# A decoder layer on 8 cores: a third layer's weights prepared later, z and the own tokens first, and a seam in two halves

**Profiler page.** One profiled execution on the slowest core, in us unless ns is written; L12 is line 12 of the kernel. 1 busy time (PEld: TensorE's weight loads), 2 busy tenths in 40 slices (PEclk: granted clock), 3 DMA queues, 4 the chain that ended last, 5 costly groups with the idle time before them and its releaser, 6 DMA issues.

```text
span 83.4 us, 1467 instructions; the slowest of 8 cores (82.9 to 83.4 us)
## 1 busy us (share of the span) xinstructions
PE 75.3 (90%) x530; PEld 55.4 (66%) x530; DVE 57.9 (69%) x161; ACT 34.6 (42%) x80; POOL 39.3 (47%) x63
## 2 busy tenths in 40 slices
PE   3989968999998999999999999986999969989970
PEld 3979835297463566675764447875998959976830
DVE  1196689579999989999989767056263545977530
ACT  6002536388577898755274404300110014372520
POOL 2033172198989849999999972220000020500300
PEclk9999999999999999999999999999999999999999
DMA  0979999999960000000000000000000000000001
GB/s 5 277 155 258 309 302 330 283 370 336 329 247 28 8 0 0 4 0 0 0 4 0 0 0 0 8 0 0 0 0 0 0 0 8 0 0 0 0 0 63
DMA packets 3319, 6.93 MB, mean 83 GB/s; under 512 B 496, under 2 KB 1520, under 8 KB 3184
## 3 DMA queue, kind: packets, MB, share of 16 engines
q1 hardware_dynamic: 3312, 6.84, 26.6%
HBM read 6.71 MB, written 0.13 MB: 82 GB/s over the span
## 4 chain that ended last, share of the span: by engine, by line
PE 50%; POOL 13%; DVE 11%; DMA 10%; SPq 7%; issue 4%; ACT 0%; DVEq 0%; ACTq 0%; POOLq 0%
DMA rows<-in_packed 10%; PE PS L365 9%; SPq L257 7%; PE PS L448 7%; PE PS L464 5%; POOL v_half L785 5%; PE PS L534 5%; PE PS L341 4%; PE PS L540 4%; PE PS L518 2%; PE PS L473 2%; PE PS L419 2%; PE PS L432 2%; POOL v_part L774 2%; POOL w_v L799 1%
## 5 line engine op out<-in xcount | busy, mean ns | idle before, releaser
L931 DVE SCALAR_TENSOR_TENSOR xc<-PS,small,xc 128x446 f32<-128x446 f32 (+2 forms) x30 | 19.1, 672 | 1.7 <-ACT xc L595 1.4
L341 PE MATMUL PS<-before_own 128*128 128x128 f32 x122 | 17.9, 299 | 1.7 <-DVE before_own L878 1.3
L341 PEld LDWEIGHTS PS<-before_own 128*128 128x128 f32 x122 | 16.8, 213 | 2.3 <-DVE before_own L878 1.3
L365 PE MATMUL PS<-hT,w_x 128*128 128x448 f32 x36 | 15.3, 547 | 0.0
L365 PEld LDWEIGHTS PS<-hT,w_x 128*128 128x128 f32 x36 | 6.3, 190 | 4.5 <-issue 4.0
L633 ACT ACTIVATE xc<-xc 128x448 f32<-128x448 f32 x10 | 5.6, 584 | 6.0 <-DVE xc L931 6.0
L595 ACT ACTIVATE xc<-PS,small 128x448 f32<-128x448 f32 x10 | 6.3, 630 | 2.8 <-PE PS L365 1.6
L762 POOL TENSOR_TENSOR rs<-ve,mhalf 128x2 f32<-128x2 f32 x4 | 3.0, 742 | 8.1 <-DVE ve L889 8.1
L838 POOL TENSOR_TENSOR src<-xsd,ex_slot 128x512 f32<-128x512 f32 x6 | 6.3, 1081 | 0.0
L884 DVE BATCH_NORM_STATS2 st<-x_all 128x6 f32<-128x256 f32 x8 | 3.0, 418 | 4.0 <-DMA x_all<-in_packed 3.8
L983 DVE TENSOR_TENSOR past_src<-PS,w_past 128x512 f32<-128x512 f32 x8 | 5.4, 681 | 0.3 <-PE PS L464 0.3
(11 more groups left out here) (167 smaller groups left out, 137.6 us busy)
## 6 DMA issues: line engine op xcount, KB each, us to landing
x_all<-in_packed SPq DMA_DIRECT2D x4, 256.0 KB, 4.9
experts_w<-in_packed SPq DMA_DIRECT2D x1, 1024.0 KB, 12.6
w_x<-in_packed SPq DMA_DIRECT2D x1, 640.0 KB, 8.5
w_z<-in_packed SPq DMA_DIRECT2D x1, 512.0 KB, 8.3
w_out_sb<-in_packed SPq DMA_DIRECT2D x1, 512.0 KB, 9.2
w_qk<-in_packed SPq DMA_DIRECT2D x1, 512.0 KB, 11.7
cb_m<-in_packed SPq DMA_DIRECT2D x1, 448.0 KB, 9.3
rows<-in_packed SPq DMA_DIRECT2D x1, 288.0 KB, 8.6
```

The lines of the kernel that those rows point to most:

```text
L341: pe.matmul(PS[:, WARM_BANK, 0:P], before_own[:, :], before_own[:, :], start=True, stop=True)
L365: mm = pe.matmul(unit_psum(n), w_x[:, M_AT[m], kd, :], hT[:, kd, 2 * pair:2 * pair + 2, 0:PAST], start=(kd == 0), stop=(kd == KD - 1))
L931: dve.scalar_tensor_tensor(mine[:, :, tap:], unit_psum(n)[:, :, 0:PAST - tap], conv_w[:, m, HALO - tap:TAPS - tap], mine[:, :, tap:], ALU. ...
```

**Starting point.**

- median of 3 runs: 85.86 us (85.85 to 86.0)
- the profiled execution: its time; its span: 85.26 us; 83.4 us (cores 82.9 to 83.4)
- granted TensorE clock: 0.995 to 1.0 on all cores
- busy: PE; DVE; ACT; POOL: 75.3; 57.9; 34.6; 39.3 us
- last add of the first layer's output channels: ends at 51.90 us
- transposes' wait for `w_heads` (TensorE, at 26.78 us): 0.3 us
- past products, TensorE, two groups of 8 at 128x32: 0.87 us each
- idle of GpSimd ahead of the third norm's power (L862): 10.3 us

**Reference program.**

```python
x = x + _L0_attn_ref(_layernorm(x))     # B=4, L=256, D=256
x = x + _L0_xattn_ref(_layernorm(x), itok, ctx, ctx, ctx)
x = x + _L0_ffn_ref(_layernorm(x), ...)

# _L0_attn_ref: HID=512, H=64 heads of 8 channels, N=128
zxbcdt = x @ W_in.T                     # z 512, xBC 512+128+128, dt 64
xBC = _causal_conv_silu(xBC, conv_w)    # 4 taps
a = softplus(dt_raw + dt_bias) * -exp(A_log)
CB = einsum('bcihn,bcjhn->bcijh', Cc, Bc)
M = CB * exp(masked cumulative differences of a) * dt
y = einsum('bcijh,bcjhp->bcihp', M, xs) + (carried state) + D * xs
yz = y * silu(z)
yn = yz * rsqrt(mean(yz * yz) + EPS) * norm_w
out = yn @ W_out.T

# _L0_ffn_ref
v = x @ Wv
logits = einsum('bhld,hdr->bhlr', v, router_w)   # 16 heads of 16 channels, 2 routes
o = ...                                          # then centred and scaled by head
```

**Patch.** On GpSimd the preparation of the third layer's weights goes from the front of its program to behind the second norm's power, and the expert masks go ahead of the product of the past weights. On TensorE z, the transposes of the own tokens and their product of B and C go ahead of unit 5; z has a PSUM bank of its own, so it waits for `ex_sb` and not for the own taps. ScalarE follows that order. The past products are made by token: for each of the four sequences the own C is stationary (32 columns) and 224 past tokens move, then ScalarE copies and two transposes turn the result. Level 0 and level 1 each go ahead of one more tile of past tokens on TensorE, and the weighing follows on VectorE. The seam is cut into channels 0 to 255 and 256 to 511, where it was 384 and 128. The first three places of the diff (two new semaphores and the tile `cb_rows`) are left out, as is the body of the preparation, which is moved and not altered.

```diff
@@ -205,12 +207,14 @@
         DT_BANK = UNIT_BANKS[2]
-        LEVEL_BANKS = (1, 5, 1)
-        SEAM_BANKS = (1, 2)
+        Z_BANK = 1
+        LEVEL_BANKS = (5, 1, 1)
+        SEAM_BANKS = (7, 2)
+        HALF_HID = HID // 2
         TOK_BANKS = (4, 0)
-        YZT_BANKS = (6, 0)
-        VAR_BANKS = (4, 6)
-        WARM_BANK = UNIT_BANKS[1]
+        YZT_BANKS = (5, 0)
+        VAR_BANKS = (4, 7)
+        WARM_BANK = UNIT_BANKS[0]
         OWN_TILE = B * (OWN + HALO)
         def own_psum(m):
@@ -235,10 +239,10 @@
             return ap.rearrange("p (b t) -> p b t", b=B)
-        def past_psum(c, b, n=1):
-            at = B * H + (c * B + b) * OWN
-            return PS[0:ROWS[c], 3, at:at + n * OWN]
+        def past_psum(c):
+            at = B * H + c * P
+            return PS[0:ROWS[c], 3, at:at + P]
         def tok_psum(n, c):
@@ -412,34 +416,27 @@
             past_weights()
-            pe.wait_ge(in_z, 16)
-            pe.wait_ge(hT_own_ready, B)
-            pe.wait_ge(own_taps, HALO * MX)
-            for kd in range(KD):
-                mm = pe.matmul(PS[:, 5, :], hT_own[:, kd, :], w_z[:, kd, :], start=(kd == 0), stop=(kd == KD - 1))
-            mm.then_inc(z_ps, 1)
-            past_channels(5)
-            def past_products(pair):
-                pe.wait_ge(xc_ready, pair * (MZ + 1) + 1)
-                if pair:
-                    pe.wait_ge(cb_past_sb, C)
-                else:
-                    pe.wait_ge(cb_own_sb, 1)
-                for b in range(2 * pair, 2 * pair + 2):
-                    for c in range(C):
-                        mm = pe.matmul(past_psum(c, b), xc[:, MB, b, c * P:c * P + ROWS[c]],
-                                       xc_own[:, MC, b * OWN:(b + 1) * OWN], start=True, stop=True)
+            def past_products():
+                pe.wait_ge(xc_ready, MZ + 2)
+                pe.wait_ge(cb_own_sb, 1)
+                for b in range(B):
+                    mm = pe.matmul(PS[b * OWN:(b + 1) * OWN, 3, 0:PAST], xc_own[:, MC, b * OWN:(b + 1) * OWN],
+                                   xc[:, MB, b, :], start=True, stop=True)
+                mm.then_inc(cb_rows_ps, 1)
+            def past_products_turned():
+                pe.wait_ge(cb_rows_sb, 1)
+                for c in range(C):
+                    mm = pe.transpose(past_psum(c), cb_rows[:, c * P:c * P + ROWS[c]], ident[:, :])
                 mm.then_inc(cb_past_ps, 1)
             def level(lv):
                 pe.wait_ge(cbm_ready, 1)
-                if lv == 0:
+                if lv == 1:
                     pe.wait_ge(term_ready, 1)
-                if lv == 1:
-                    pe.wait_ge(z_sb, 1)
                 if lv == 2:
                     pe.wait_ge(ex_sb, 2)
                 mine = SLOTS_OF[lv]
@@ -465,44 +462,51 @@
                                           xc[:, m, 2 * pair + i, c * P:c * P + ROWS[c]], ident[:, :])
                 mm.then_inc(past_tok_ps, 1)
-            def seam(done, bank, first_tile, tiles):
+            def seam(g):
+                pe.wait_ge(past_taps[HALO], len(UNITS) - 2 + g)
+                pe.wait_ge(past_src_ready, past_units(len(UNITS) - 2 + 2 * g))
+                pe.wait_ge(cb_past_sb, C)
                 for c in range(C):
-                    pe.wait_ge(past_src_ready, done)
                     for b in range(B):
-                        mm = pe.matmul(PS[b * OWN:(b + 1) * OWN, bank, 0:tiles * P], cb_past[0:ROWS[c], c * B + b, :],
-                                       past_src[0:ROWS[c], b // 2, c, b % 2, first_tile * P:(first_tile + tiles) * P],
+                        mm = pe.matmul(PS[b * OWN:(b + 1) * OWN, SEAM_BANKS[g], 0:HALF_HID], cb_past[0:ROWS[c], c * B + b, :],
+                                       past_src[0:ROWS[c], b // 2, c, b % 2, g * HALF_HID:(g + 1) * HALF_HID],
                                        start=(c == 0), stop=(c == C - 1))
                 mm.then_inc(seam_ps, 1)
+            pe.wait_ge(in_z, 16)
+            pe.wait_ge(hT_own_ready, B)
+            pe.wait_ge(ex_sb, 1)
+            for kd in range(KD):
+                mm = pe.matmul(PS[:, Z_BANK, :], hT_own[:, kd, :], w_z[:, kd, :], start=(kd == 0), stop=(kd == KD - 1))
+            mm.then_inc(z_ps, 1)
             pe.wait_ge(xc_own_ready, 2)
             for m in range(MZ):
                 mm = pe.transpose(PS[:, 4, m * P:(m + 1) * P], xc_own[:, m, :], ident[:, :])
             mm.then_inc(xs_own_ps, 1)
             pe.wait_ge(ex_sb, 2)
             pe.matmul(PS[:, 3, H:H + P], xc_own[:, MB, :], xc_own[:, MC, :], start=True, stop=True).then_inc(cb_own_ps, 1)
+            past_channels(5)
             past_by_token(1)
             past_channels(6)
             past_by_token(2)
             past_by_token(3)
             past_channels(7)
-            past_products(0)
             past_channels(8)
+            past_products()
             past_by_token(4)
             level(2)
             past_channels(9)
-            past_products(1)
+            past_products_turned()
             past_by_token(6)
+            level(0)
             past_by_token(7)
-            level(0)
+            level(1)
             past_by_token(8)
-            level(1)
             past_by_token(9)
-            pe.wait_ge(term_ready, 2)
-            pe.wait_ge(cb_past_sb, 2 * C)
-            seam(past_units(len(UNITS)) - 1, SEAM_BANKS[0], 0, MZ - 1)
-            seam(past_units(len(UNITS)), SEAM_BANKS[1], MZ - 1, 1)
+            seam(0)
+            seam(1)
             pe.wait_ge(past_taps[HALO], len(UNITS))
@@ -648,31 +652,31 @@
             act.activation(ex_own[:, :, :], PS[:, 3, half:half + (NL + 1) * H].rearrange("p (i h) -> p i h", h=H),
                            ACT.Exp).then_inc(ex_sb, 1)
             act.preload_act_table_set("silu_and_others")
-            act.wait_ge(w_past_ps, 1)
-            act.activation(w_past[:, :, :, :, :].rearrange("p a c b h -> p (c b) a h"),
-                           PS[:, 0, :].rearrange("p (i a h) -> p i a h", a=2, h=H), ACT.Copy).then_inc(w_past_ready, 1)
-            first_tap(4)
             for group in range(2):
                 act.wait_ge(own_taps, 3 * HALO * (group + 1))
                 mine = xc_own[:, 3 * group:3 * group + 3, :]
                 act.activation(mine, mine, ACT.Silu).then_inc(xc_own_ready, 1)
-            def copy_past_products(pair):
-                act.wait_ge(cb_past_ps, pair + 1)
+            first_tap(4)
+            act.wait_ge(w_past_ps, 1)
+            act.activation(w_past[:, :, :, :, :].rearrange("p a c b h -> p (c b) a h"),
+                           PS[:, 0, :].rearrange("p (i a h) -> p i a h", a=2, h=H), ACT.Copy).then_inc(w_past_ready, 1)
+            def copy_past_products():
+                act.wait_ge(cb_past_ps, 1)
                 for c in range(C):
-                    act.activation(cb_past[0:ROWS[c], c * B + 2 * pair:c * B + 2 * pair + 2, :],
-                                   past_psum(c, 2 * pair, 2).rearrange("p (b t) -> p b t", b=2), ACT.Copy)\
+                    act.activation(cb_past[0:ROWS[c], c * B:(c + 1) * B, :],
+                                   past_psum(c).rearrange("p (b t) -> p b t", b=B), ACT.Copy)\
                        .then_inc(cb_past_sb, 1)
-            unit_silu(0)
-            unit_silu(1)
             act.wait_ge(z_ps, 1)
-            act.activation(z[:, :], PS[:, 5, :], ACT.Silu).then_inc(z_sb, 1)
-            first_tap(5)
+            act.activation(z[:, :], PS[:, Z_BANK, :], ACT.Silu).then_inc(z_sb, 1)
             act.wait_ge(xs_own_ps, 1)
             act.activation(xs_own[:, :], PS[:, 4, :], ACT.Copy).then_inc(xs_own_sb, 1)
             act.wait_ge(cb_own_ps, 1)
             act.activation(cb_own[:, :], PS[:, 3, H:H + P], ACT.Copy).then_inc(cb_own_sb, 1)
+            unit_silu(0)
+            unit_silu(1)
+            first_tap(5)
             unit_silu(2)
             unit_silu(3)
             first_tap(6)
@@ -681,12 +685,13 @@
             act.activation(junk[:, :], cb_diag[:, :], ACT.Copy, accum_out=cbd[:, :]).then_inc(diag_sum, 1)
             unit_silu(5)
             first_tap(7)
-            copy_past_products(0)
             unit_silu(6)
             first_tap(8)
+            act.wait_ge(cb_rows_ps, 1)
+            act.activation(cb_rows[:, :], PS[:, 3, 0:PAST], ACT.Copy).then_inc(cb_rows_sb, 1)
             unit_silu(7)
             first_tap(9)
-            copy_past_products(1)
+            copy_past_products()
             def scale_w_out(m):
@@ -766,46 +771,6 @@
-            pool.wait_ge(in_w3, 16)
-            pool.wait_ge(in_rows, 16)
-            pool.tensor_tensor(router_d[:, :].rearrange("p (h d) -> p h d", h=QH), router[:, :, :, 1], router[:, :, :, 0],
-                               ALU.subtract).then_inc(prep3, 1)
...
-            ins.then_inc(w3_ready, 1)
-            pool.wait_ge(w_exp, 1)
-            pool.tensor_tensor(w_heads[:, :, 0:PAST], w_heads[:, :, 0:PAST], dt_heads[:, :, 0:PAST], ALU.mult)\
-                .then_inc(w_heads_ready, 1)
```

(76 more changed lines are left out.)

**Effect.** Change in run time: -0.64%.

| | before | after |
|---|---|---|
| median, 4 runs each | 85.93 us | 85.35 us |
| lowest to highest | 85.85 to 86.0 | 85.29 to 85.48 |
| ratio of the times, 95% interval | | 0.9936 [0.9908, 0.9965] |
| profiled execution: time; span of the slowest core | 85.26; 83.4 us | 85.33; 83.5 us |

The changed kernel is 0.6 us faster by the runs. Three executions among those used in this document came out at 88 to 94 us, with some cores of one die at a lower granted clock, and medians and ratios leave them out.

What follows compares the result with a forecast made beforehand. Between about 26 and 52 us TensorE and VectorE are nearly full and the kernel waits on whichever hands over last. Terms: 1.2 + 0.3 - 0.7 = 0.8 us less; forecast 85.15 us, range 84.4 to 85.9.

Steps and rivals of the forecast that it cites:

- The levels' earlier place wins VectorE about 1.2 us: Before the last weighing: level 1 ahead of the last two tiles' transposes ends VectorE's 0.97 us idle, plus 0.3 us earlier.
- Halving the seam wins 0.3 us behind the last weighing: From the last weighing's end to the last add: equal seam halves cut 2.15 us to 1.85 us with hand-overs.
- ScalarE's new order delays unit 5's tap: ScalarE doing z, own tokens and own products first makes VectorE's tap 0.6 to 0.7 us later, pushing all behind it.
- The past products take 0.7 us of TensorE instead of 1.7: On TensorE: one pass of four column groups plus two transposes takes about 0.7 us, where the table has 1.7 us.
- The preparation behind the second norm fits its gap and costs nothing: GpSimd's 9.35 us of third-layer preparation fills most of a 10.3 us idle gap, about 0.9 us slack; counted as nothing.
- An earlier product of past weights is a small gain of its own: TensorE waited only 0.3 us for GpSimd's product of past weights; called a small gain of its own.

**Why the prediction was right in its time, and where its steps missed.**

The forecast was 85.15 us, faster, in a range of 84.4 to 85.9; the kernel took 85.35 us against 85.93. Times of stages below run from ScalarE's first reading of the step sizes in each core and are means of eight cores. The "last weighing" is VectorE's last product of past tokens with their decay weights, the "last add" the end of the first layer's output channels.

**The main cause** of the gain is that level 0 and level 1, two of the three sums over a core's own tokens, stand one tile of past tokens earlier, so that VectorE no longer waits for level 1 ahead of its last weighings. With the levels alone put back into the changed kernel, VectorE waited 1.0 us for level 1 again, the last add came 0.87 us later (at 35.15 us, against 34.28), and the kernel took 86.42 us. But this place pays only together with two other parts. With the levels' place as the only change to the old kernel it took 86.27 us, more than the old kernel's 85.83. With everything but the halved seam it took 86.08 us, with everything but the cheaper past products 85.94 us. These parts do not add up: each lets the others work.

Step by step:

- *The levels' earlier place wins VectorE about 1.2 us.* This term was too large by a third. The waits did go: 0.29 us for a tile and 0.97 us for level 1 before, none after. The step took one thing as given, that VectorE's own operations keep their times. `coef`, a small operation of 128x64 on the way, took 0.53 to 0.59 us before and 1.16 to 1.18 us after, so some 0.6 us came back; from unit 5's tap to the last weighing the net was 0.82 us (18.36 to 17.54). Nor did the levels do it alone: with their place as the only change VectorE idled 0.96 us in that stretch instead of 1.40, as TensorE, still with the old past products, was not done with level 1 in time.
- *Halving the seam wins 0.3 us behind the last weighing.* This step failed. The seam is the product that carries the weighed past tokens into the own ones. The way from the last weighing to the last add is 2.15 us before and 2.19 after, as the half seam of 1.07 us (0.95 was reckoned), a gate (0.42 against 0.35) and an add of 0.42 and their hand-overs follow one another; before, only a quarter of the channels was last. On the old kernel the halves alone were no gain, 86.18 us. What they do is another thing: the channels of the first half are weighed two weighings ahead of the end, so their part of the seam runs beside the last two. With the old cut in the changed kernel, a part of 384 channels waits for the last but one weighing, TensorE idles 0.6 us, and the way is 2.79 us; with the levels' place as the only change to the old kernel it is 2.71 us.
- *ScalarE's new order delays unit 5's tap (VectorE's first operation on the sixth unit of past channels) by 0.6 to 0.7 us.* The term was too large, and another part cancelled it. With the old order in the changed kernel the tap stands at 14.20 us in the mean (14.00 on four cores, 14.4 on four), and in the new order at 14.55, a delay of 0.35 us. Moving the preparation of the third layer's weights alone brings the tap of the old kernel forward by 0.37 us, from 14.54 to 14.17, as the product of past weights is no longer late. So the tap did not move, 14.54 us before and 14.55 after. And what the order was for, an earlier sum of the own tokens on GpSimd, was missing from the account: in the old order its last add ends at 32.88 instead of 32.47 us and holds the first add of VectorE up by 0.86 us. Loss and gain of the order cancel: with the old order in the changed kernel it took 85.33 us.
- *The past products take 0.7 us of TensorE instead of 1.7, and are in no sum.* They took 0.58 and 0.38 us, 0.96 in all, so 0.8 us were saved and not 1.0. And the saving did count: with the old ones in the changed kernel VectorE waited 0.29 us for level 1 and the last add came 0.39 us later.
- *The preparation behind the second norm fits its gap and costs nothing.* It fitted, ending 2.4 us ahead of the third norm's power, where 0.9 us was reckoned. It was not free: VectorE's scaling of the second norm took 0.69 us beside GpSimd's first operation instead of 0.41, and the products with the expert masks 2.3 us instead of 1.5. The stretch from that scaling to the sum ahead of the third norm is 9.29 us in every kernel that had the move and 8.89 in every one that had not.
- *An earlier product of past weights is a small gain of its own.* It was larger. TensorE began the transposes of that product 0.49 us earlier in the mean (9.85 to 9.36), and up to 0.9 us on one core, as it no longer stood behind a preparation that had waited for the load of `rows` (1.76 us in core 1 before). With the preparation put back into the changed kernel, transposes at 9.36 us gave a last add at 34.28 to 34.47 and transposes at 10.88 gave one at 35.86. The two effects of the move nearly cancel: 0.59 us won at the last add, 0.40 given back, and 85.60 us without the move against 85.35, two medians of different measurements (0.9987 and 0.9936 of the old kernel's time, with intervals that just touch).

So the sum, 0.8 us up to the last add, met 0.77 us measured, by luck: its three terms were 1.2, 0.3 and -0.7, and the same three stretches measured 0.82, -0.04 and -0.01. Behind the last add, 0.40 us that the account put at nothing were given back, and 0.35 us were left at the end of the profiled executions. Nor does 85.15 us follow from the 0.8: taken off the 85.86 us then known, it gives 85.06. That the time came out inside the range says little for the steps.

**What to carry to other kernels.**

A wait taken from one engine is only worth what the next hand-over lets through: here an earlier level paid only once the seam behind it was cut so that its first part needed nothing recent, and TensorE was freed of 0.8 us ahead of it. Put parts of a change in and out one at a time in both directions: of three added singly two lost and one made no difference that could be told, while of five removed singly three (the levels' place, the halved seam, the cheaper past products) lost about as much as the whole change had gained or more, and one (the order of z) did nothing. Work that is moved into an idle stretch of GpSimd is priced by what VectorE does beside it, and work in front of a short product on the path by the load that it waits for.

**What was not expected of the hardware.**

- VectorE operations whose inputs are all in SBUF can take much longer beside a GpSimd operation. The second norm's scaling, a tensor_scalar of 128x256 f32, took 0.41 us alone and 0.69 us beside `router_d`, GpSimd's first operation of the preparation (56.03 to 56.64 us in core 1 after): it ended at 56.79, 0.15 us after that operation, as it did on every core of the six kernels with the move. The products with the expert masks took 0.76 us for two, and 1.51 to 1.53 beside the preparation. Operations of VectorE that read PSUM kept their times, 0.68 us for a 128x512 weighing, beside the same engine at work.
- The cost depends on phase. `coef`, two SBUF inputs of 64 columns, took 0.51 to 0.59 us in the five kernels with the old order of z, and 1.16 to 1.21 us in the five with the new but for one core at 0.79, by where it met GpSimd's row of operations on `src`, 1.04 us apart. In core 1 after:

```profile
34.27 6.24 POOL L808 TENSOR_TENSOR src<-xsd,ex_slot 128x512 f32<-128x512 f32 x6
```

The fifth of these ended near 39.47, and `coef` at 39.55. In all ten kernels and on all eight cores `coef` ended 0.08 to 0.09 us after an operation of that row. In the kernels with the old order it started when the third had run for 0.6 us, and ended behind that one; in those with the new it started just before the end of the fourth, and ended behind the fifth; in the core with 0.79 us it started within the fifth and ended behind it. So its end follows the operation beside it on GpSimd, and its length is mostly a wait. Nothing in the change was aimed at it, and it cost 0.6 us.

The Trainium skill, "SBUF — State Buffer", section "Who interferes with whom", has it that a VectorE instruction with two SBUF inputs contends with a GpSimd instruction that reads SBUF, and that one in a two-port mode does as well, with the later one blocked until the first is done; a tensor_scalar is among those it names. The traces agree: 0.41 against 0.69 us for the scaling, 0.76 against 1.52 us for the mask products, 0.5 to 0.6 against 1.2 us for `coef`. That the two-port mode was the reason for the scaling is not shown by a run here.
